# Attention on eight cores: the next image's key and query projections one slot later, its values projection two slots later

## The diff under test

For each late image the normalisation stays in slot r = 5. The key and query projection goes from r = 6 to r = 7 (the eighth slot), the high parts on ScalarE from r = 7 to r = 0 of the next period, the low parts on VectorE from r = 0 to r = 1. The values projection goes from r = 1 to r = 3 and its copy on ScalarE from r = 2 to r = 4. The writes of the parts and the stacked reloads each go one slot later. No instruction is added, taken away or altered.

```diff
 for _j, _s in PREP_SLOT.items():
-    G_SLOT[_s], JOB_SLOT[_s + 1], HI_SLOT[_s + 2], LO_SLOT[_s + 3] = _j, *[EARLY_JOBS + _j - EARLY] * 3
+    G_SLOT[_s], JOB_SLOT[_s + 2], HI_SLOT[_s + 3], LO_SLOT[_s + 4] = _j, *[EARLY_JOBS + _j - EARLY] * 3
 VALUE_SLOT = {-12: 0, -11: 1, -10: 2, -9: 3, -8: 4, -7: 5, -6: 6, -5: 7, -3: 8, -2: 9, -1: 10}
-VALUE_SLOT.update({s + 4: j for j, s in PREP_SLOT.items()})
+VALUE_SLOT.update({s + 6: j for j, s in PREP_SLOT.items()})
 COPY_SLOT = {s + 1: j for s, j in VALUE_SLOT.items()}
...
-K_WRITE_SLOT = [-40, None, None, None, -37, -36, -35, -30, -28, 0, 3] + [s + 4 for s in _late]
-Q_WRITE_SLOT = [None, None, -38, None, 0, 4, -29, 5, 5, None, 7] + [s + 4 for s in _late]
-STACK_SLOT = [-39, None, None, None, -33, -32, -31, -26, -25, 3, 6] + [s + 9 for s in _late]
+K_WRITE_SLOT = [-40, None, None, None, -37, -36, -35, -30, -28, 0, 3] + [s + 5 for s in _late]
+Q_WRITE_SLOT = [None, None, -38, None, 0, 4, -29, 5, 5, None, 7] + [s + 5 for s in _late]
+STACK_SLOT = [-39, None, None, None, -33, -32, -31, -26, -25, 3, 6] + [s + 10 for s in _late]
```

## The computation

```python
# layer 0: x + attention(groupnorm(x)); every image attends to 3 or 4 neighbour images
q = xt @ wq.T + bq
kv = xt[:, idx].reshape(B, T, Kn * L, c)
k = kv @ wk.T + bk
v = kv @ wv.T + bv
...
scores = jnp.einsum('btqhd,btkhd->bthqk', qh, kh) / math.sqrt(dh)
attn = jax.nn.softmax(scores + key_bias[None, :, None, None, :], axis=-1)
out = jnp.einsum('bthqk,btkhd->btqhd', attn, vh).reshape(B, T, L, c)
out = out @ w_out.T + b_out
...
# layer 1: x + four sweeps (down, up, right, left) of 15 steps over groupnorm(x)
new = cur + jax.nn.relu(_conv1d(prev, w))     # 128 to 128 channels, 9 taps
```

## Baseline

| | |
|---|---|
| median time | 410.18 us |
| the profiled execution: its time, span | 409.44 us, 407.6 us |
| TensorE matmul busy | 387.3 us (95%) |
| TensorE weight load busy | 308.3 us (76%) |
| VectorE busy | 309.3 us (76%) |
| ScalarE busy | 154.9 us (38%) |
| GpSimd busy | 187.6 us (46%) |
| chain that ended last | PE 74%, DVE 15%, issue 3%, ACT 3%, DMA 3% |

### One profiled run, no edit

The page is one execution under the profiler, slowest core; times in us unless marked ns, Lnnn a source line. Parts: engine busy times, 40 slices in busy tenths (PEclk is TensorE's granted clock), DMA queues, the critical chain, the costliest instruction groups (busy, mean ns, idle before and its releaser), DMA issues.

```text
span 407.6 us, 13025 instructions; the slowest of 8 cores (404.3 to 407.6 us)
## 1 busy us (share of the span) xinstructions
PE 387.3 (95%) x5480; PEld 308.3 (76%) x5480; DVE 309.3 (76%) x874; ACT 154.9 (38%) x325; POOL 187.6 (46%) x166
## 2 busy tenths in 40 slices
PE   7996988999999999999999998999999989999997
PEld 3565867777777677677677554989999989999996
DVE  3999975797888788798898977666666666667665
ACT  1782655565666566466465676400000000000000
POOL 8400355884888988869777020122211111114342
PEclk9999898999999999999999999999999999999999
DMA  7468584134133313214100003100000000000111
GB/s 176 147 159 217 169 233 162 41 93 129 42 93 99 71 66 87 60 66 106 39 2 2 3 2 96 82 4 2 4 4 3 2 4 3 3 2 3 53 54 69
DMA packets 14341, 27.04 MB, mean 66 GB/s; under 512 B 1690, under 2 KB 10090, under 8 KB 14154
## 3 DMA queue, kind: packets, MB, share of 16 engines
q1 hardware_dynamic: 14246, 26.19, 23.0%
q10 hardware_dynamic: 36, 0.02, 0.0%
HBM read 16.78 MB, written 9.31 MB: 64 GB/s over the span
## 4 chain that ended last, share of the span: by engine, by line
PE 74%; DVE 15%; issue 3%; ACT 3%; DMA 3%; SPq 1%; DVEq 0%; ACTq 0%
PE ps_t L1223 14%; PE ps_m L1223 11%; PE ps_t L1019 11%; PE ps_o L1223 10%; PE ps_o L1149 9%; PE ps_m L1005 9%; DVE row_max L804 6%; PE ps_o L1044 2%; PE ps_o L1165 2%; PE ps_k L1080 1%; DMA qstack<-max_rows 1%; DMA cst<-small_dram 1%; DVE stats L798 1%; DVE sums L518 1%; DVE recip L884 1%
## 5 line engine op out<-in xcount | busy, mean ns | idle before, releaser
L804 DVE TENSOR_REDUCE row_max<-ps_m 128x1 f32<-128x512 f32 x208 | 122.3, 635 | 33.3 <-PE ps_m L1005 33.1
L703 ACT ACTIVATE probs<-ps_t 128x512 f32<-128x512 f32 x177 | 96.5, 596 | 65.3 <-PE ps_t L1019 63.8
L518 POOL TENSOR_TENSOR sums<-probs 128x1024 f32<-128x1024 f32 x23 | 54.6, 2374 | 79.9 <-ACT probs L703 79.9
L518 POOL TENSOR_TENSOR sums<-sums,probs 128x1024 f32<-128x1024 f32 x36 | 85.5, 2376 | 7.0 <-ACT probs L703 2.4
L1005 PE MATMUL ps_m<-kstack,qstack 96*128 96x256 f32 x384 | 83.2, 298 | 1.4 <-DVE row_max L804 1.3
L1019 PE MATMUL ps_t<-qstack,kstack 98*128 98x256 f32 x354 | 80.1, 309 | 3.9 <-DMA qstack<-max_rows 2.3
L1019 PEld LDWEIGHTS ps_t<-qstack,kstack 98*128 98x128 f32 x354 | 55.1, 191 | 23.6 <-issue 12.8
L1005 PEld LDWEIGHTS ps_m<-kstack,qstack 96*128 96x128 f32 x384 | 61.6, 194 | 4.8 <-DVE row_max L804 2.8
L612 POOL COPY state<-before 128x104 f32<-128x104 f32 x44 | 12.1, 274 | 105.0 <-DVE before L969 105.0
L1149 PE MATMUL ps_o<-probs,v 128*32 128x256 f32 x768 | 51.9, 385 | 0.0
L1223 PE MATMUL ps_o<-before,w_pairs 128*64 128x91 f32 x960 | 47.7, 241 | 0.0
(11 more groups left out here) (144 smaller groups left out, 459.1 us busy)
## 6 DMA issues: line engine op xcount, KB each, us to landing
parts_of_k_and_q<-parts SPq DMA_DIRECT2D x29, 256.0 KB, 3.5
kstack<-parts_of_k_and_q SPq DMA_DIRECT2D x17, 256.0 KB, 3.6
qstack<-parts_of_k_and_q SPq DMA_DIRECT2D x12, 256.0 KB, 4.0
kstack<-parts_of_k_and_q SPq DMA_DIRECT2D x17, 128.0 KB, 3.5
x_all<-x_dram SPq DMA_DIRECT2D x4, 512.0 KB, 8.8
w_later<-sweep_dram SPq DMA_DIRECT2D x1, 1728.0 KB, 8.4
qstack<-parts_of_k_and_q SPq DMA_DIRECT2D x12, 128.0 KB, 3.9
out_dram<-out_cols SPq DMA_DIRECT2D x3, 416.0 KB, 2.4
```

The lines of the kernel that those rows point to most:

```text
L518: engine.tensor_tensor(sums[:, place, :], first, probs[:, tile % P_RING, :], ALU.add).then_inc(s_add[adder], 1)
L703: nc.scalar.activation(probs[:, n % P_RING, 512 * half:512 * half + 512], score_bank(2 * n + half)[0][:, :], ACT.Exp, scale=SCALE).then_in ...
L804: vec.tensor_reduce(row_max[:, p % 2, w, half:half + 1], ps_m[m % M_RING][:, 0:n * L], AX.X, ALU.max).then_inc(s_mr, 1)
```

## Forecast, written ahead of the run

In attention TensorE's own work was taken as the chain almost everywhere, with only its short gaps able to shrink. Gains of 2.2 and 1.2 us, less perhaps 1.2 us, left about 2.2 us: 408.0 us, range 406.0 to 410.3 us.

## On the chip

The edit saved 1.2% of the run time.

The kernel takes 405.44 us after the change (median of 4 runs, 404.05 to 406.58), against 410.24 us before (409.35 to 410.80): a ratio of 0.9884, 95% interval 0.9839 to 0.9929. In some runs of a kernel the cores of one die show a lower granted clock and the time is over 2% longer; medians and ratios here are of the other runs.

The account below looks back on a forecast made before the run.

Parts of the forecast that it names:

- The 0.59 us wait for a maximum: TensorE's wait two slots after the light eighth slot, in three-neighbour periods; forecast to mostly go, 0.4 us in each of three.
- counted as even: Values projection leaving the second slot: may open a gap of about 0.24 us there, fills 0.23 us behind the fourth.
- The step that failed: Low parts push maxima in the second and third slots; perhaps 1.2 us of the gain is given back.
- The sum: Gains of 2.2 us over nine periods and 1.2 us over three, perhaps 1.2 us given back: about 2.2 us left.
- The way to the other side: Slots one and two: TensorE waits 0.5 us more per nine periods than it gains, 414.5 us; slower by over 0.3%: 0.11.

## Looking back

### Why the prediction was right in its direction and wrong in its size

**The main cause.** Both projections now stand behind slots that hold scores and row scores alone, where TensorE used to idle for an exponential or a maximum. Neither move does it alone. From the third to the thirteenth of the copies of the transposed maxima that ScalarE makes once in each period, a stretch with eight of the nine late images, the kernel took 154.88 us before and 151.19 us after, 3.7 us less. With the values projection alone moved it took 154.6 us, with the key and query projection (and its parts, writes and reloads) alone 153.5 us. Those two gains add up to 1.6 us; the other 2.1 us exist only with both.

**What the key and query projection does.** It was forecast that the projection fills 0.24 us of idle time behind the eighth slot, and it did: in a period with four neighbours and both keys and queries to project, it takes 0.86 us out of the seventh slot and adds 0.45 us to the eighth and 0.10 us to the first, a net 0.31 us. With everything else of the change in place but this projection left ahead of the eighth slot's scores, the stretch took 154.5 us; its place alone is thus worth 3.3 us once the rest is there. It was also forecast that VectorE gets its row scores up to 1 us sooner. After the change VectorE idles 1.16 us ahead of the eighth slot's maxima instead of 1.88 us. The 0.59 us wait for a maximum behind a query with three neighbours became one of 0.21 us.

**What the values projection does.** It was counted as even: a gap filled behind the fourth slot, another opened ahead of the third. Where it was moved alone, that held; a period with four neighbours went from 16.37 to 16.43 us and the time did not change (ratio 1.0012, 0.999 to 1.0034). Beside the moved key and query projection it did not hold against leaving it where it was. The low parts then lie in the second slot too, and the values projection, which writes the same bank, waited for them by 0.16 us in a period with four neighbours and keys and queries to project, and by 0.58 and 0.36 us behind queries with three; with four neighbours and keys alone to project there was no such wait. To move it clear of them and into a light slot took a period with keys and queries from 16.29 to 16.01 us. To move it clear of them only, into the third slot, gave 16.30 us, and over the kernel no gain at all (ratio 1.0014, 0.9997 to 1.0031): there it costs its full 0.43 us, while the fourth slot grows by only 0.14 us when it takes it.

**The step that failed.** The sum took 2.2 us for nine filled gaps of 0.24 us and 1.2 us for the waits behind three queries with three neighbours, and then subtracted 1.2 us because low parts in the second slot would push the maxima of the second and third slots back. That subtraction is the largest miss. It was real once, in the opening: behind the first query the third slot grew from 2.03 to 2.34 us, with TensorE waiting 0.24 us for a maximum, and the piece from that query's second slot to its sixth went from 6.72 to 7.07 us on the cores that ran it at a granted clock of 1.00. In the eight other periods with a projection it took nothing away: with four neighbours and keys and queries to project the third slot took 2.59 us before and 2.60 us after; behind one query with three neighbours the third slot grew by 0.17 us, but with the second it took 3.63 us and not 4.32 us as before, and behind the other 3.23 us and not 3.42 us. Nor did it show where the key and query projection stayed in place: there, moving the low parts one slot later left the stretch at 154.5 us, against 154.6 us without, and again cost time in the opening alone (7.07 us for the piece, against 6.67 us). Why it costs time behind the first query and not behind the others was not tried.

**The other terms.** The gain of a period was mis-sized as well. The six periods of the stretch behind four neighbours gained 0.34 to 0.48 us each, 2.2 us in all, where 0.24 us each makes 1.4 us. The two behind three neighbours gained 0.79 and 0.52 us, 1.3 us in all, as forecast (0.24 and 0.4 us each); but the 0.59 us wait that stood for all of them was there behind one of them only; behind the other it was 0.15 us, and behind the first query TensorE waited for no maximum. The ninth image, the first to be prepared, gave no gain clear of the scatter: its projection left the seventh slot 0.76 us shorter, and TensorE then waited for the DMA with the next query's rows of maxima, 0.95 to 2.53 us on the cores before and 0.86 to 2.78 us after. No term of the sum had that wait.

**A gain that was not in the sum.** The stage (from one copy of the maxima to the next) behind the last query with three neighbours holds no projection and still lost 0.15 us: in its seventh slot TensorE's wait for the maximum that VectorE takes behind the two reciprocals went from 0.42 to 0.27 us, since the values projection in the fourth slot gave VectorE that much more time. The values projection moved alone does the same; with the values projection in the second or third slot the 0.42 us stay. Together: 2.2, 1.3 and 0.15 us, less 0.35 us in the opening, make 3.3 us.

**The rest of the distance.** The measured medians lie 4.8 us apart, the traces 3.3 us. In another comparison of the same two kernels the ratio was 0.9923 (0.9893 to 0.9953), 3.2 us of 411.3 us, with the same stretch of 151.2 us. The third copy of the maxima starts anywhere from 70.3 to 74.5 us in both kernels, and the slowest core decides. Beside the DMA wait, the granted clock makes that difference. In three traces (one before, two after the change) it fell to 0.50, 1.2 GHz, between 60 and 70 us on six cores; they reached the third copy at 72.8 to 74.5 us, the eighteen others at 70.3 to 72.8 us. Ahead of the fall the six had waited 1.99 to 2.78 us for the DMA, while sixteen of the eighteen waited less than 2 us; that the wait brings the clock down is not shown, as the other two waited 2.08 and 2.67 us and kept it, and no run changed the wait or the clock to try it. So the first comparison holds about 1.5 us that the traces do not give to the change, and it is that scatter which took the median below the range, whose lower end was 406.0 us: 3.3 us off 410.2 us is 406.9 us.

**The way to the other side** was that low parts, statistics and maxima collide in the second slot and TensorE waits 0.5 us more in each of nine periods (which on 410.2 us makes 414.7 us and not the 414.5 us given). Such a wait did arise with the key and query projection moved alone, 0.58 us behind a query with three neighbours, but only 0.16 us in a period with four; in the full change nothing stands there to wait.

### What to carry to other kernels

Where the busiest engine is full on average, look for slots in which it idles a few tenths of a microsecond for a neighbour's answer, and put independent work behind exactly those slots: the same values projection cost 0.14 us in a light slot and 0.43 us in a full one. Place the work after whatever the waiting engines need next, not ahead of it: with the rest of the change in place, that order alone was worth 3.3 us here. And try two moves together before judging them one by one, above all when they share a buffer: alone they gave 0.25 and 1.35 us, together 3.7 us. Then look at the periods outside the regular stretch too, where the same change cost 0.35 us.

### What the runs showed of the hardware

Each time TensorE goes from products that write 32 columns at a time (values and sums, lines 1149 and 1044) to a full 128-column weight load, the load comes with 0.41 us of idle time that the profile calls issue or puts down to ScalarE: 38 times between 76 and 220 us on core 4, before the change and after it. It is idle time of the weight load; the matmuls have no gap there, as the row of the 32-column products reaches up to the load (core 4 after the change):

```profile
107.15 1.07 PE L1149 MATMUL ps_o<-probs,v 128*32 128x256 f32 x16
...
108.15 0.30 PEld L1019 LDWEIGHTS ps_t<-qstack,kstack 98*128 98x128 f32 x2 [0.41 <-issue]
```

In the run with the values projection in the third slot the 0.41 us stood ahead of that projection and no longer ahead of the next scores, so it goes with the switch, whatever comes behind it:

```profile
116.28 0.52 PEld L1181 LDWEIGHTS ps_k<-cst,g 128*128 128x128 f32 x4 [0.41 <-issue]
116.72 0.30 PEld L1019 LDWEIGHTS ps_t<-qstack,kstack 98*128 98x128 f32 x2
```
 The Trainium skill, TensorEngine Tiling (Array Packing), section Key Properties, says that a change of the tiling mode drains TensorE; the 0.41 us agree with that, though no run here took the switch away.

Matmul busy time is not the matmuls' own work alone. From the third to the thirteenth copy on core 4 it was 151.60 us before and 149.79 us after, for the same matmuls at a granted clock of 1.00, so half of the 3.7 us that the stretch lost had been counted as busy. The Trainium skill, Perfetto Trace Analysis, section Identifying the Most-Contended Engine, says that matmul busy time is not a good measure of how close TensorE is to its roofline, and here the trace agrees in that the busy time fell with the waits while the work stayed the same. What showed the change was the start of one recurring instruction, whose distance from the third copy to the thirteenth was the same on eight cores to within 0.1 us, where whole runs of one kernel differed by over 2 us.
